# Dense 16-head attentions: one unit of maxima behind every second score tile in place of two behind every fourth

### What is the reference?

```python
qkv = x @ w_qkv
q, k, v = jnp.split(qkv, 3, axis=-1)
q, k, v = (to_heads(q), to_heads(k), to_heads(v))
...
scores = jnp.einsum('bhqd,bhkd->bhqk', q, k) / math.sqrt(dh)
attn = jax.nn.softmax(scores, axis=-1)
out = jnp.einsum('bhqk,bhkd->bhqd', attn, v)
out = out.transpose(0, 2, 1, 3).reshape(B, S, D)
return out @ w_out + b_out
```

### What was edited?

`BURST` becomes 1 for the two dense attentions and stays 2 for the causal one. In `due` the number of units issued behind tile `n` of a head goes from `(n + 1) * 32 // 128 * 2` to `(n + 1) * 32 // 64`: from two units behind tiles 3, 7, 11, ... to one behind tiles 1, 3, 5, ... The products of a group of four tiles are issued behind tiles 1, 5, 9, ... (`LATE` is 6), after a unit that falls due behind the same tile. Nothing is computed differently, and the number of instructions of each kind stays.

```diff
     TURN = S - 7
     LATE = 4 if causal else 6
-    BURST = 2
+    BURST = 1 if not causal else 2
     OUT = 4 if causal else 6
```

### What did one profiled run look like?

How to read it: one execution, slowest core, us unless ns; L and a number is a source line. 1 busy time by engine, 2 the same in 40 slices (tenths; PEclk the granted TensorE clock), 3 DMA queues, 4 the chain that set the end, 5 groups by cost and what they waited for, 6 DMA issues and landing times. The chain is left out here.

```text
span 4587.2 us, 84440 instructions
## 1 busy us (share of the span) xinstructions
PE 3839.0 (84%) x32017; PEld 1791.9 (39%) x32021; DVE 3075.6 (67%) x4722; ACT 2448.9 (53%) x4900; POOL 1238.8 (27%) x1204
## 2 busy tenths in 40 slices
PE   5769997760799999787999997688986789999967
PEld 4623333640333333332222223365655622222246
DVE  5367774458666566657999993435994389999732
ACT  2336665252244444433888885344542358888833
POOL 1520000420188888100000000134882500000015
PEclk6979999785899999987999998788996879999969
DMA  3711110520000000001000000120001620000017
GB/s 110 216 68 40 40 40 21 157 90 0 9 3 3 6 3 3 17 1 68 24 26 30 30 21 3 52 69 15 1 1 63 193 72 25 30 30 30 12 38 224
DMA packets 97250, 216.34 MB, mean 47 GB/s; under 512 B 22103, under 2 KB 47823, under 8 KB 96207
## 3 DMA queue, kind: packets, MB, share of 16 engines
q1 hardware_dynamic: 79395, 172.78, 11.9%
q0 software_dynamic: 13408, 24.81, 1.7%
q10 hardware_dynamic: 4044, 13.36, 0.8%
HBM read 169.35 MB, written 31.20 MB: 44 GB/s over the span
## 5 line engine op out<-in xcount | busy, mean ns | idle before, releaser
L1432 DVE TENSOR_REDUCE 33_heads_mx<-33_heads_mps 128x1 f32<-128x1024 f32 x512 | 602.5, 1219 | 47.9 <-PE 33_heads_mps L1282 45.5
L1432 DVE TENSOR_REDUCE 56_heads_mx<-56_heads_mps 128x1 f32<-128x1024 f32 x512 | 602.6, 1219 | 46.7 <-PE 56_heads_mps L1282 44.1
L1402 ACT ACTIVATE 33_heads_p<-33_heads_sps 128x512 f32<-128x512 f32 x1024 | 553.7, 596 | 86.3 <-PE 33_heads_sps L1308 83.1
L1402 ACT ACTIVATE 56_heads_p<-56_heads_sps 128x512 f32<-128x512 f32 x1024 | 553.6, 596 | 86.2 <-PE 56_heads_sps L1308 83.0
L2442 ACT ACTIVATE 22_latent_heads_p<-22_latent_heads_ring 128x512 f32<-128x512 f32 x512 | 277.4, 595 | 359.7 <-PE 22_latent_heads_ring L2361 359.7
L1432 DVE TENSOR_REDUCE 7_heads_mx<-7_heads_mps 128x1 f32<-128x1024 f32 (+7 forms) x384 | 333.7, 908 | 146.4 <-PE 7_heads_mps L1290 100.6
L2465 DVE TENSOR_REDUCE 22_latent_heads_mx<-22_latent_heads_ring 128x1 f32<-128x512 f32 x512 | 323.0, 684 | 146.3 <-PE 22_latent_heads_ring L2340 146.3
L1402 ACT ACTIVATE 7_heads_p<-7_heads_sps 128x512 f32<-128x512 f32 (+3 forms) x640 | 308.2, 534 | 154.8 <-PE 7_heads_sps L1311 115.3
L1308 PE MATMUL 33_heads_sps<-31_head_rows_qs,31_head_rows_ks 123*32 123x512 bf16 x4096 | 314.7, 383 | 7.9 <-ACT 33_heads_p L1402 5.0
L1308 PE MATMUL 56_heads_sps<-52_head_rows_qs,52_head_rows_ks 123*32 123x512 bf16 x4096 | 314.3, 383 | 8.0 <-ACT 56_heads_p L1402 5.0
L2357 PE MATMUL 22_latent_heads_ring<-22_latent_heads_qc,18_mla_mem_keys 64*128 64x512 f32 x1024 | 272.8, 610 | 3.4 <-DMA 19_mla_loop_mem_mrow<-22_latent_heads_mT 3.4
(11 more groups left out here) (1245 smaller groups left out, 6974.3 us busy)
## 6 DMA issues: line engine op xcount, KB each, us to landing
3_routed_weights<-in_L0f_experts SPq DMA_DIRECT2D x39, 514.0 KB
9_routed_weights<-in_L0f_experts SPq DMA_DIRECT2D x39, 514.0 KB
51_routed_weights<-in_L3f_experts SPq DMA_DIRECT2D x39, 514.0 KB
58_routed_weights<-in_L3f_experts SPq DMA_DIRECT2D x39, 514.0 KB
39_hale_masks_qs<-scratch_q_parts SPq DMA_DIRECT2D x45, 96.0 KB
39_hale_masks_ks<-scratch_k_parts SPq DMA_DIRECT2D x45, 96.0 KB
yT<-scratch_results SPq DMA_DIRECT2D x16, 256.0 KB, 4.3
y<-scratch_results SPq DMA_DIRECT2D x16, 256.0 KB, 4.5
```

Source lines behind the costliest of these rows:

```text
L1402: act.activation(pslot[x % PS][:, 0:CW - off], sps[e % SB][:, 0:CW - off], ACT.Exp, scale=SCALE / 2).then_inc(ex_done, 1)
L1432: dve.tensor_reduce(mx[h % 2][:, i, half:half + 1], mps[x % 2][:, 0:w], AX.X, ALU.max).then_inc(mx_taken, 1)
```

### How fast was the old version?

| what | before |
|---|---|
| median of 3 runs | 4577.93 us (4576.18 to 4582.94) |
| the profiled execution: time, span | 4589.26 us, 4587.2 us |
| PE busy | 3839.0 us (84%) |
| DVE busy | 3075.6 us (67%) |
| ACT busy | 2448.9 us (53%) |
| score tiles of the dense attentions, first to last start | 2165.0 to 2806.7 us and 3736.5 to 4377.9 us |
| DVE, maxima of one dense attention | 602.5 us (512 units, 1219 ns each) |
| ACT, exponentials of one dense attention | 553.7 us (1024 tiles, 596 ns each) |

### What did the forecast say?

PE's own work was to bound the dense attentions, DVE following: a round of 2.57 us in place of 2.50, 0.065 us over 236 rounds, 15 us a stage, 31 us in both, giving 4609 us (range 4570 to 4630).

### Did it help?

The edit cost 0.97% of the run time.

The changed kernel takes 4621.77 us (median of six runs, 4620.22 to 4631.15) against 4578.71 us before (median of six, 4576.18 to 4582.94): slower by 43.1 us, a ratio of 1.0097 (95% interval 1.0084 to 1.0110).

What follows compares the result with a forecast made beforehand.

Steps and rivals of the forecast that it cites:

- PE sets the pace once the wait is gone: Dense attentions, new order: PE's round takes 2.57 us, DVE needs 2.35 us for two units and follows PE.
- The price of a single unit: Unit alone in PE's queue: 0.32 us as in the causal loop, 0.21 us work and some 0.1 us change-over.
- The size: Both dense attentions: 0.065 us more a round over 236 rounds, 15 us a stage, 31 us in both; kernel 4609 us.
- The two tiles ahead of a unit: PE's two score tiles before a unit of maxima: 0.53 us from start to start, against 0.44 us ahead of products.
- the added change-over: PE's round in the dense attentions: single units add a second change-over in and out, 0.19 us.
- the removed wait: PE's wait for DVE at a pair's second unit: the new order removes it, 0.13 us a round on average.
- The way to the other side: Change-overs hide behind neighbouring matmuls; DVE sets about 2.40 us a round, saving 50 us, kernel 4528 us; chance of faster 0.17.

### Why was the prediction right?

**The main cause.** The changed kernel takes 43.1 us more (4621.77 against 4578.71 us), of which 41.1 us lie in the two dense attentions. A unit of maxima is two matmuls of 48 rows by 128 columns, placed among the score tiles and the products with the values; a round is four score tiles, their products and two units. PE pays about 0.1 us each time it goes over from score tiles to units and about 0.1 us when it leaves them. Units that come singly double the number of these change-overs. With DVE's reductions cut to half, so that PE waits for DVE in neither order, the score tiles of one attention took 612.5 us with units in pairs and 663.8 us with single units: 51.3 us for the change-overs alone. Against that stands the wait for DVE that the change removes, 29.2 us an attention (641.7 us before, 612.5 us with short reductions). The difference is 22 us an attention, and the trace of the changed kernel shows 20.0 and 21.1 us. (The 612.5 us drop out of that difference, so the agreement says no more than that single units take as long with short reductions as with full ones: 663.8 and 661.7 us.)

**PE sets the pace once the wait is gone: right.** The prediction said that PE's own work would fill the round and DVE would follow. In the new order PE is never idle before a unit in the steady part of the attention (2200 to 2740 us), while DVE waits 65.8 us for it in one attention (45.5 us before), and cutting DVE's reductions from 1.22 to 0.69 us left the attention as long as it was (663.8 against 661.7 us).

**The price of a single unit: right.** It was read as 0.32 us, 0.21 of streaming and 0.1 of change-over, from the causal loop, where a unit already stood by itself ahead of products. It measured 0.31 to 0.32 us.

**The size: right in sign, somewhat too small.** The prediction put the round at 2.57 us. The two tiles ahead of a unit, taken as 0.53 us, cost 0.55 to 0.56 us, and the round is 2.61 us; why they cost more than ahead of a pair is open. So the added change-over, taken as 0.19 us a round, was 0.22, and the removed wait, taken as 0.13, was 0.12. With that 31 us became 41 us in the two attentions, and the forecast of 4609 us became 4622.

**The way to the other side: not taken.** The prediction feared that the change-overs might hide behind neighbouring matmuls, which would have given 4528 us (its own terms, 0.1 us in 472 rounds, make 47 us and so 4531). They did not hide in this unit's form. With the units moved away from the products the kernel took 4616.6 us and the round 2.59 us: a tile ahead of a unit cost 0.32 us, a tile ahead of products 0.22 us.

**Not a matter of ACT running dry.** ACT waits more for score tiles now (127.0 against 83.1 us), which looks like a cause and is a result. With the units moved away from the products its idle time in one piece fell from 0.54 to 0.37 us, and the round hardly moved. And with units in 32-column matmuls over 112 rows PE made no score tile for 1.3 us at a time, against 1.18 us in the changed kernel, and the round was 2.61 us in both.

**What the change-over is.** The prediction counted change-overs without saying what they are. Score tiles and products have weights of 123 or 128 rows and up to 32 columns, and no price is seen between them (0.44 us for two tiles, 0.86 for products). A unit has 48 rows by 128 columns. Made in 32-column matmuls over 48 rows it still paid (768.0 us an attention, 3.04 us a round), and on 112 rows by 128 columns it paid as well (761.7 us). In 32-column matmuls over 112 rows, with as much streaming as in both, it paid nothing: 664.2 us, 2.61 us a round. So the price is one of changing how the array is divided, in rows or in columns, and not of maxima or of their DVE partner. Each of these three forms was run once; the two that paid took about 100 us an attention more than the one that did not. The Trainium skill, page "TensorEngine Tiling (Array Packing)", section "Key Properties", says that changing the tiling mode drains TensorE, and that changing the tile alone does not; by that rule the score tiles and the 32-column units over 112 rows share one mode, and the other two forms of a unit have modes of their own. The runs agree on which forms pay and put the price of a change at about 0.1 us each way; that the engine drains meanwhile, no trace here shows.

### What carries over to other kernels?

Where PE's queue mixes matmuls that divide the array differently, count the changes of division and not only the streamed columns: here each cost about 0.1 us, half of the 0.21 us that a unit streams. Group work of one form into bursts for as long as the wait that the burst brings (0.12 us a round here, which has four score tiles and two units) stays below the change-overs that it saves (0.22 us a round); a wait seen in the trace is not a gain to be had if what removes it costs more. Take the price of the new order from a place in the same trace where it already occurs, start to start.

### Seen beside it

Changing how the array is divided costs the same with the columns changed, the rows changed or both: two score tiles before a unit took 0.55 to 0.56 us in place of 0.43 to 0.44, and a unit 0.54 us in place of 0.43 (48 rows by 32 columns; 112 rows by 128 columns), against 0.31 to 0.32 us in place of 0.21 for the unit of the kernel itself (48 by 128). That a unit of eight small matmuls and one of two large ones pay alike was not expected.
